# DLRM tower on one Trainium2 core: the feature buffer held slot by slot instead of sample by sample

## The chip, the cores and the metric

The kernel runs on 1 core of one Trainium2 chip. The metric is device microseconds of one execution. The kernel before took 442.05 us as the median of 3 runs (440.2 to 443.69). A change of about 1% is what such a measurement can tell from none.

The engines are called PE (TensorE; PEld is its weight loads), DVE (VectorE), ACT (ScalarE), POOL (GpSimd) and SP (SyncE). SBUF is the working memory, PSUM the memory that PE writes its results to.

## The reference

For each of 2048 samples there are 27 feature vectors of 128 floats: the dense one and one looked up in each of 26 tables (1,000 to 125,000 rows). All pairs of the 27 are multiplied (351 dot products), joined to the dense vector, and go through three layers.

```
e = stack([tbl_f[ids[:, f]] for f in range(26)], axis=1)        # 2048 x 26 x 128
combined = concatenate([dense[:, None, :], e], axis=1)          # 2048 x 27 x 128
inter = einsum('bfd,bgd->bfg', combined, combined)              # 2048 x 27 x 27
z = concatenate([dense, inter[:, iu, ju]], axis=1)              # 128 + 351 columns
h = concatenate([z, dense], axis=1)                             # 607 columns
h = maximum(h @ W_top1 + b_top1, 0)                             # 512
h = maximum(h @ W_top2 + b_top2, 0)                             # 256
y = h @ W_top3                                                  # 1
```

All of it is float32.

## The kernel before

The 2048 samples are worked on in 8 pairs of tiles, a tile being 128 samples (in the code `i` counts pairs, `u` is 0 or 1 for the tile within the pair). Each tile needs its 27 feature vectors transposed, the 128 numbers of a vector along the partitions, in `feat[:, u]`. The 27 vectors are called slots, and they come by three ways:

- Slot 0, the dense vector, is loaded for a whole pair by SP into `staged`.
- Seven tables of 1,000 rows (slots 1 to 7) are kept in SBUF as `parts`. DVE makes one-hot matrices of the ids (L632, eight instructions for each table and pair, from ids that L620 converts), PE multiplies them with `parts` (L414), and ACT keeps the result in `staged` (L832), again for a whole pair. In the last pair two of these seven are fetched instead (`late_rows`, L650).
- The other 19 tables (slots 8 to 26) are fetched by POOL with one indirect DMA for each slot and tile (L339), 128 rows at a time: 304 gathers, and four for `late_rows`. Six groups of 4, 4, 4, 4, 2 and 1 slots are transposed by PE into one of two banks of `turn_ps` (L377), and DVE copies each group into `feat` (L665); ACT does so for the very first tile (L826).

DVE copies a tile's eight staged slots from `staged` into `feat` with one instruction (L658), 1024 elements in each partition. 16 such copies are made.

Once a tile's slots are all in `feat`, PE multiplies them in four blocks of 32 samples (L393): per sample one weight load of the sample's 32 slots (27 and five of zeros) and one matmul with its 27 slots. Each float32 matmul is two instructions in the trace, so a block is 64. Four samples lie side by side in the four column groups of the array, 32 columns each. ACT copies a block out of `gram_ps` (L818), DVE transposes and picks the diagonals (L672 to L678), PE transposes these (L404), DVE places them in `zt` (L683), and the layers follow (L427, L429, L446; L838 on ACT; L715 and L717 on DVE).

The order on each engine is written out by hand, with semaphores between the engines. A loop runs over pairs 1 to 5; pair 0, pair 6 and pair 7 are written out. In the loop PE takes tile 0's four blocks, among them the transposes of tile 1's rows, then tile 1's blocks, among them the next pair's picks and transposes. POOL's list is nothing but gathers. A group's gather waits until PE has turned the next group of the tile that held the same buffer a pair earlier. In the very first pair the gathers wait for their ids alone.

In `feat` the sample is the outer and the slot the inner axis: the 32 slots of one sample stand side by side in 128 bytes, and the matmuls read them so, while every copy into `feat` writes single floats 128 bytes apart. The half `feat[:, 1]` also serves as staging for the seven tables before the first tile is placed in it.

Of the kernel before, what the change touches and what calls it, by code (L numbers as in the profile page):

```python
# [20 lines left out]
F32 = mybir.dt.float32  # L21
# [7 lines left out]
P = 128  # L29
# [7 lines left out]
F = len(SLOTS)  # L37
# [4 lines left out]
SUB = 32  # L42
# [3 lines left out]
CR = ROWS // CHUNKS  # L46
# [5 lines left out]
NL = len(LATE)  # L52
NE = NS - NL
NF = len(FETCHED)
S0 = 1 + NS
# [14 lines left out]
def group_turn(i, u, g):  # L70

    if isinstance(i, int) and i == 0:
        return SKIPPED + u * NG + g
    return i * (2 * TURNS) + (u * TURNS + (g + 1 if g else 0))
# [7 lines left out]
def turn_bank(u, g, first):  # L82

    return group_turn(0, u, g) % BANKS if first else (u * TURNS + (g + 1 if g else 0)) % BANKS
# [22 lines left out]
def tower(nc, dense_t, ids_fetched, ids_selected, tables, w1_pairs, w1_dense, w2, w3, b1, b2, out):  # L107
# [9 lines left out]
    with ExitStack() as ctx:  # L117
        def sb(name, shape, dt):
            return ctx.enter_context(nc.sbuf_tensor(name, shape, dt))
# [4 lines left out]
        def sem(name):  # L124
            return ctx.enter_context(nc.semaphore(name))
# [18 lines left out]
        ids_s = sb("ids_s", [CR, NS, N], F16)  # L144
        onehot = sb("onehot", [CR, RING, CHUNKS, N], F32R)
        staged = sb("staged", [P, S0, N], F32)
        feat = sb("feat", [P, 2, P, SUB], F32)

        gram = sb("gram", [P, 2, F, SUB], F32)
        z = sb("z", [P, 2, F + K_MAX, SUB], F32)  # L150
# [5 lines left out]
        y = sb("y", [P, B // P], F32)  # L156
        yt = sb("yt", [B // P, P], F32)

        staging = feat[0:CR, 1, :, :].rearrange("p s f -> p (s f)")
        tables_s = [staging[:, k * ROW:(k + 1) * ROW] for k in range(STAGES)]  # L160
        leading = [z[0:CR, :, :, :].rearrange("p u g f -> p (u g f)")[:, k * ROW:(k + 1) * ROW]
                   for k in range(2)]
# [28 lines left out]
        feat_zero = sem("feat_zero")  # L191
# [27 lines left out]
        def columns(half):  # L219
            return slice(0, N) if half is None else slice(half * P, (half + 1) * P)  # L220
# [148 lines left out]
        def _(pe):  # L369
# [11 lines left out]
            def gram_blocks(i, u, c, last=False):  # L381

                if c == 0:

                    pe.wait_ge(turn_taken, group_turn(i, u, NG - 1) + (BANKS + 1))
                    pe.wait_ge(staged_taken, i * 2 + (u + 1))
                    if last:
                        pe.wait_ge(late_taken, u + 1)
                pe.wait_ge(gram_taken, i * (2 * GRAMS) + (u * GRAMS + c + 1))
                for k in range(GB):  # L390
                    for s in range(QUADS):
                        sample = (c * GB + k) * QUADS + s
                        m = pe.matmul(gram_ps[s * SUB:(s + 1) * SUB, c % 2, k * F:(k + 1) * F],  # L393
                                      feat[:, u, sample, :], feat[:, u, sample, 0:F],
                                      start=True, stop=True)
                m.then_inc(grammed, 1)

# [79 lines left out]
            def pair(i, before_last=False):  # L477

                gram_blocks(i, 0, 0)  # L480
                gram_blocks(i, 0, 1)
                turn_rows(i, 1, 0)
# [133 lines left out]
        def _(dve):  # L616
# [30 lines left out]
            def place_late(u):  # L647

                dve.wait_ge(late_turned, u + 1)
                dve.tensor_copy(feat[:, u, :, S0 - NL:S0].rearrange("d p s -> d s p"),  # L650
                                pick_bank[:, 0:NL * P].rearrange("d (s p) -> d s p", p=P)).then_inc(late_taken, 1)

            def place_staged(i, u, last=False):

                slots = S0 - NL if last else S0
                dve.wait_ge(pick_taken, i * NS + (slots))
                dve.wait_ge(staged_in, i * 16 + 16)
                dve.tensor_copy(feat[:, u, :, 0:slots].rearrange("d p s -> d s p"),  # L658
                                staged[:, 0:slots, u * P:(u + 1) * P]).then_inc(staged_taken, 1)

            def place_rows(i, u, g, first=False):

                a, b = GROUPS[g]
                dve.wait_ge(turned, group_turn(i, u, g) + (rows_free + 1))
                dve.tensor_copy(feat[:, u, :, a:b].rearrange("d p s -> d s p"),  # L665
                                turn_ps[:, turn_bank(u, g, first), 0:(b - a) * P]
                                .rearrange("d (s p) -> d s p", p=P)).then_inc(turn_taken, 1)

# [17 lines left out]
                    .then_inc(turn_taken, 1)  # L686

            dve.sem_inc(turn_taken, BANKS + SKIPPED)
            dve.memset(feat[:, 0, :, F:SUB], 0.0).then_inc(feat_zero, 1)
            for u in range(2):  # L690

                dve.memset(gram[:, u, :, :], 0.0).then_inc(z_done, 1)
# [14 lines left out]
            dve.wait_ge(onehot_done, NS)  # L707
            convert_ids(1)
            place_staged(0, 0)
            dve.memset(feat[:, 1, :, F:SUB], 0.0).then_inc(feat_zero, 1)  # L710

            def score(i, u, ps=mlp_ps):

# [97 lines left out]
        @block.scalar  # L811
        def _(act):
            def keep_grams(i, u, c):

                if c == 0:
                    act.wait_ge(z_done, i * 2 + (u + 1))
                act.wait_ge(grammed, i * (2 * GRAMS) + (u * GRAMS + c + 1))
                act.activation(gram[:, u, :, c * GB:(c + 1) * GB].rearrange("p g j -> p j g"),  # L818
                               gram_ps[:, c % 2, 0:GB * F].rearrange("p (j g) -> p j g", j=GB),
                               ACT.Copy).then_inc(gram_taken, 1)  # L820

            def place_first_rows(g):

                a, b = GROUPS[g]
                act.wait_ge(turned, group_turn(0, 0, g) + (rows_free + 1))
                act.activation(feat[:, 0, :, a:b].rearrange("d p s -> d s p"),  # L826
                               turn_ps[:, turn_bank(0, g, True), 0:(b - a) * P]
                               .rearrange("d (s p) -> d s p", p=P), ACT.Copy).then_inc(turn_taken, 1)

            def keep_pick(i, o):  # L830
                act.wait_ge(picked, i * NS + (o + 1))
                act.activation(staged[:, 1 + o, :], pick_ps, ACT.Copy).then_inc(pick_taken, 1)  # L832

            def keep_hidden(i, n, ps=mlp_ps, half=None):

                x = columns(half)
                act.wait_ge(hidden, i * C1 + (n + 1 + (C1 if half == 1 else 0)))
                act.activation(h1[:, n, x], ps[:, x], ACT.Relu, bias=b1s[:, n:n + 1]).then_inc(hidden_taken, 1)  # L838

            def make_high(o, cut):  # L840
                act.wait_ge(leading_done, o + 1)
                act.activation(parts[:, o, 0, :], cut, ACT.Copy).then_inc(high_done, 1)  # L842

            act.sem_inc(gram_taken, 2)
            act.sem_inc(pick_taken, 1)
            for o in range(NS):
                make_high(o, leading[o % 2])
                if o > 0:
                    keep_pick(0, o - 1)
                    place_first_rows(o - 1)  # L850
            keep_pick(0, NS - 1)

            def pair(i, before_last=False):

                keep_grams(i, 0, 0)
                keep_grams(i, 0, 1)
                keep_grams(i, 0, 2)
                keep_hidden(i - 1, 0)
                keep_grams(i, 0, 3)
                keep_hidden(i - 1, 1)  # L860
                act.wait_ge(staged_taken, i * 2 + 2)
                keep_pick(i + 1, 0)
                keep_hidden(i - 1, 2)
                keep_pick(i + 1, 1)
                keep_hidden(i - 1, 3)
                keep_grams(i, 1, 0)
                keep_pick(i + 1, 2)
                keep_grams(i, 1, 1)
                keep_pick(i + 1, 3)
                keep_grams(i, 1, 2)  # L870
                keep_pick(i + 1, 4)
                keep_grams(i, 1, 3)
                if not before_last:
                    keep_pick(i + 1, 5)
                    keep_pick(i + 1, 6)

            keep_grams(0, 0, 0)
            keep_grams(0, 0, 1)
            act.wait_ge(staged_taken, 2)
            keep_pick(1, 0)  # L880
            keep_grams(0, 0, 2)
            keep_pick(1, 1)
            keep_grams(0, 0, 3)
            keep_pick(1, 2)
            keep_pick(1, 3)
            keep_pick(1, 4)
            keep_grams(0, 1, 0)
            keep_grams(0, 1, 1)
            keep_pick(1, 5)
            keep_grams(0, 1, 2)  # L890
            keep_pick(1, 6)
            keep_grams(0, 1, 3)
            act.wait_ge(mlp_in, 80)
            with act.Fori(1, NP - 2) as i:
                pair(i)
            pair(NP - 2, before_last=True)

            i = NP - 1
            for c in range(GRAMS):
                keep_grams(i, 0, c)  # L900
            for n in range(C1):
                keep_hidden(i - 1, n, ps=pick_ps if n % 2 else mlp_ps)
            for c in range(GRAMS):
                keep_grams(i, 1, c)
            for half in range(2):
                for n in range(C1):
                    keep_hidden(i, n, ps=pick_ps if (n + half) % 2 else mlp_ps, half=half)
# [31 lines left out]
```

## Time and profile before

| | |
|---|---|
| median of 3 runs | 442.05 us |
| the profiled execution's own time | 442.8 us |
| its span | 440.9 us |
| mean granted TensorE clock | 0.911 |
| busy: PE, PEld, DVE, ACT, POOL | 323.1, 282.9, 270.1, 85.8, 317.9 us |
| gathers (L339) | 308, from 2.6 us to 418.6 us |
| copies into feat from PSUM (L665, DVE) | 90, 78.9 us |
| copies into feat from staged (L658, DVE) | 16, 17.8 us |
| interaction matmuls (L393) | 4096 instructions, in 64 blocks |

The span is what the trace holds, from the first to the last instruction; the execution's own time is 1.9 us longer. Busy times of different engines overlap, so they don't add up to the span. A group of instructions has a mean time for one; with that alone nothing is said of whether anyone waits for it. The waits tell that: each has the engine that stood idle and what ended its idle time ("issue" is time in which it waited for nothing that the profile shows). Ends of matmuls are modelled in the trace, so the pace of PE is read from the starts.

### The profile page before, as it was taken

To read this page: it belongs to the slowest core of one execution; us is meant where nothing else is said; L and a number is where in the kernel's file an instruction comes from. 1 tells how busy PE (TensorE), PEld (TensorE's weight loads), DVE (VectorE), ACT (ScalarE), POOL (GpSimd) and SP (SyncE) were. 2 spreads that over 40 slices of the span, in tenths; PEclk is the share of its full clock that TensorE was granted. 3 is DMA by queue.
4 is the path that set the end of the run, shared out by engine and by line. 5 is a ranking of instruction groups with operands and counts; after the bars stand their busy time and mean duration, and the time that the engine had idled before them with its cause. 6 is when DMAs were issued, how large, how long until landed. Compare 5 with 4: busy or idle time off the path is not lost.

```text
span 440.9 us, 13722 instructions
## 1 busy us (share of the span) xinstructions
PE 323.1 (73%) x5733; PEld 282.9 (64%) x5733; DVE 270.1 (61%) x681; ACT 85.8 (19%) x168; POOL 317.9 (72%) x315
## 2 busy tenths in 40 slices
PE   0055569846977986797869886598859877957787
PEld 0055458735867875786758765597649776946676
DVE  3077758916952894479735993379816883456342
ACT  2035312201220221112111221022112112102121
POOL 6777748777777777777777777777777877777700
PEclk9998869976996999699979999699979989868999
DMA  4754525364254224622263223622253222221200
GB/s 107 122 173 154 149 62 144 101 105 107 62 96 104 55 60 79 116 55 54 55 112 82 55 60 74 118 58 54 55 111 83 53 61 66 57 52 53 65 9 2
DMA packets 24128, 35.69 MB, mean 81 GB/s; under 512 B 7858, under 2 KB 17690, under 8 KB 24100
## 3 DMA queue, kind: packets, MB, share of 16 engines
q0 software_dynamic: 9856, 20.20, 22.4%
q1 hardware_dynamic: 14244, 15.06, 11.8%
q8 instruction: 23, 0.38, 0.4%
q14 instruction: 5, 0.04, 0.0%
HBM read 35.24 MB, written 0.01 MB: 80 GB/s over the span
## 4 chain that ended last, share of the span: by engine, by line
POOL 41%; DMA 16%; PE 16%; issue 16%; DVE 5%; SPq 3%; POOLq 1%; ACT 0%; DVEq 0%; ACTq 0%
POOL rows L339 40%; DMA rows<-tbl,idx 7%; PE pick_ps L414 6%; DMA ids_b<-ids_selected 6%; DMA feat<-tbl 4%; PE gram_ps L393 2%; PE turn_ps L377 2%; SPq L242 2%; DVE onehot L632 2%; PE mlp_ps L446 2%; PE mlp_ps L427 1%; POOL late_rows L339 1%; PE pick_ps L446 1%; PE pick_ps L427 1%; SPq L227 1%
## 5 line engine op out<-in xcount | busy, mean ns | idle before, releaser
L339 POOL DMA_INDIRECT rows<-tbl,idx x304 | 313.3, 1031 | 98.7 <-issue 88.7
L665 DVE COPY feat<-turn_ps 128x512 f32<-128x512 f32 (+1 forms) x90 | 77.8, 877 | 121.1 <-PE turn_ps L377 120.4
L414 PE MATMUL pick_ps<-onehot,parts 125*128 125x256 f32 x864 | 128.8, 308 | 26.2 <-DVE onehot L632 14.1
L414 PEld LDWEIGHTS pick_ps<-onehot,parts 125*128 125x128 f32 x864 | 118.7, 213 | 31.2 <-issue 25.6
L377 PE MATMUL turn_ps<-ident,rows 128*128 128x128 f32 x304 | 55.8, 303 | 74.4 <-DMA rows<-tbl,idx 73.7
L632 DVE TENSOR_SCALAR onehot<-ids_s 125x256 fp32r<-125x256 f16 x432 | 99.0, 300 | 0.7
L377 PEld LDWEIGHTS turn_ps<-ident,rows 128*128 128x128 f32 x304 | 37.7, 152 | 84.7 <-issue 48.3
L393 PEld LDWEIGHTS gram_ps<-feat 128*32 128x32 f32 x4096 | 49.3, 117 | 23.1 <-issue 18.7
L393 PE MATMUL gram_ps<-feat 128*32 128x27 f32 x4096 | 58.2, 202 | 7.6 <-issue 5.7
L818 ACT ACTIVATE gram<-gram_ps 128x216 f32<-128x216 f32 x64 | 35.9, 561 | 141.5 <-PE gram_ps L393 141.3
L427 PE MATMUL mlp_ps<-zt,w1z 117*128 117x256 f32 (+1 forms) x180 | 43.7, 380 | 6.4 <-DVE zt L683 5.8
L832 ACT ACTIVATE staged<-pick_ps 128x256 f32<-128x256 f32 x54 | 20.6, 382 | 111.5 <-PE pick_ps L414 111.5
L427 PEld LDWEIGHTS mlp_ps<-zt,w1z 117*128 117x128 f32 x180 | 31.9, 197 | 10.3 <-issue 7.1
L446 PE MATMUL mlp_ps<-w2s,h 128*128 128x256 f32 x112 | 27.9, 394 | 0.0
L838 ACT ACTIVATE h<-mlp_ps,b1s 128x256 f32<-128x256 f32 (+1 forms) x30 | 13.8, 460 | 53.4 <-PE mlp_ps L429 53.4
L446 PEld LDWEIGHTS mlp_ps<-w2s,h 128*128 128x128 f32 x112 | 21.6, 203 | 2.6
L672 DVE STREAM_TRANSPOSE z<-gram 128x864 f32<-128x864 f32 x16 | 16.9, 1054 | 4.2 <-ACT gram L818 4.2
L620 DVE TENSOR_SCALAR ids_s<-ids_b,row_id 125x1792 f16<-125x1792 int32 x8 | 9.0, 1130 | 16.6 <-DMA ids_b<-ids_selected 16.6
L658 DVE COPY feat<-staged 128x1024 f32<-128x1024 f32 (+1 forms) x16 | 17.8, 1110 | 0.0
L429 PE MATMUL mlp_ps<-zt,w1d 128*128 128x256 f32 (+1 forms) x60 | 17.1, 366 | 0.0
L842 ACT ACTIVATE parts<-z 125x1024 fp32r<-125x1024 f32 x7 | 7.4, 1058 | 35.6 <-DVE z L639 35.6
L683 DVE COPY zt<-turn_ps 117x384 f32<-117x384 f32 x16 | 13.5, 843 | 1.1 <-PE turn_ps L404 1.1
(39 smaller groups left out, 123.0 us busy)
## 6 DMA issues: line engine op xcount, KB each, us to landing
ids_b<-ids_selected SPq DMA_DIRECT2D x8, 875.0 KB
rows<-tbl,idx POOLq DMA_INDIRECT x304, 2.6
feat<-tbl SPq DMA_DIRECT2D x7, 500.0 KB
staged<-dense_t SPq DMA_DIRECT2D x8, 128.0 KB
zt<-dense_t SPq DMA_DIRECT2D x8, 128.0 KB, 2.3
w1z<-w_pairs SPq DMA_DIRECT2D x3, 234.0 KB
w1ab<-w_dense SPq DMA_DIRECT2D x2, 256.0 KB, 3.6
w2s<-w SPq DMA_DIRECT2D x2, 256.0 KB
```

What stands on the lines that cost most here:

```text
L339: pool.indirect_dma_start(to, None, tables[table], bass.IndirectOffsetOnAxis(ap=idx[:, u, n:n + 1], axis=0))\
L377: t = pe.transpose(turn_ps[:, bank, (s - a) * P:(s - a + 1) * P], rows[:, u, s - S0, :], ident[:, :])
L393: m = pe.matmul(gram_ps[s * SUB:(s + 1) * SUB, c % 2, k * F:(k + 1) * F], feat[:, u, sample, :], feat[:, u, sample, 0:F], start=True, stop ...
L414: m = pe.matmul(pick_ps, parts[:, o, q, c * D:(c + 1) * D], onehot[:, o % RING, c, :], start=(c == 0 and q == 0), stop=(c == CHUNKS - 1 an ...
L427: pe.matmul(ps[:, x], w1z[:, c, n * P:(n + 1) * P], zt[0:ZK, c, x], start=(c == 0), stop=False)
L429: pe.matmul(ps[:, x], w1d[:, n * P:(n + 1) * P], zt[:, ZC, x], start=False, stop=True).then_inc(hidden, 1)
L446: m = pe.matmul(ps, h1[:, c, u * P:(u + 1) * P], w2s[:, c, :], start=(c == 0), stop=(c == C1 - 1))
L632: t = dve.tensor_scalar(onehot[:, o % RING, c, :], ids_s[:, o, :], float(c), None, ALU.is_equal)
L658: dve.tensor_copy(feat[:, u, :, 0:slots].rearrange("d p s -> d s p"), staged[:, 0:slots, u * P:(u + 1) * P]).then_inc(staged_taken, 1)
L665: dve.tensor_copy(feat[:, u, :, a:b].rearrange("d p s -> d s p"), turn_ps[:, turn_bank(u, g, first), 0:(b - a) * P] .rearrange("d (s p) -> ...
L818: act.activation(gram[:, u, :, c * GB:(c + 1) * GB].rearrange("p g j -> p j g"), gram_ps[:, c % 2, 0:GB * F].rearrange("p (j g) -> p j g", ...
L832: act.activation(staged[:, 1 + o, :], pick_ps, ACT.Copy).then_inc(pick_taken, 1)
```

## The change

`feat` turns its two free axes round. It was `[P, 2, P, SUB]`, (half, sample, slot), and is now `[P, 2, SUB, P]`, (half, slot, sample). The size and the place of the buffer stay. A copy of slots a to b now writes (b - a) x 128 floats in one contiguous run. A sample's 32 slots stand 128 floats apart, 512 bytes, and both operands of the interaction matmuls are read with that step. The zeros of the five unused slots are one contiguous run of 640 floats. The table staging is a flat view of the same bytes as before.

```
-        feat = sb("feat", [P, 2, P, SUB], F32)
+        feat = sb("feat", [P, 2, SUB, P], F32)
...
-        staging = feat[0:CR, 1, :, :].rearrange("p s f -> p (s f)")
+        staging = feat[0:CR, 1, :, :].rearrange("p f s -> p (f s)")
...
-                                      feat[:, u, sample, :], feat[:, u, sample, 0:F],
+                                      feat[:, u, :, sample], feat[:, u, 0:F, sample],
...
-                dve.tensor_copy(feat[:, u, :, S0 - NL:S0].rearrange("d p s -> d s p"),
+                dve.tensor_copy(feat[:, u, S0 - NL:S0, :],
...
-                dve.tensor_copy(feat[:, u, :, 0:slots].rearrange("d p s -> d s p"),
+                dve.tensor_copy(feat[:, u, 0:slots, :],
                                 staged[:, 0:slots, u * P:(u + 1) * P]).then_inc(staged_taken, 1)
...
-                dve.tensor_copy(feat[:, u, :, a:b].rearrange("d p s -> d s p"),
+                dve.tensor_copy(feat[:, u, a:b, :],
                                 turn_ps[:, turn_bank(u, g, first), 0:(b - a) * P]
                                 .rearrange("d (s p) -> d s p", p=P)).then_inc(turn_taken, 1)
...
-            dve.memset(feat[:, 0, :, F:SUB], 0.0).then_inc(feat_zero, 1)
+            dve.memset(feat[:, 0, F:SUB, :], 0.0).then_inc(feat_zero, 1)
...
-            dve.memset(feat[:, 1, :, F:SUB], 0.0).then_inc(feat_zero, 1)
+            dve.memset(feat[:, 1, F:SUB, :], 0.0).then_inc(feat_zero, 1)
...
-                act.activation(feat[:, 0, :, a:b].rearrange("d p s -> d s p"),
+                act.activation(feat[:, 0, a:b, :],
                                turn_ps[:, turn_bank(0, g, True), 0:(b - a) * P]
                                .rearrange("d (s p) -> d s p", p=P), ACT.Copy).then_inc(turn_taken, 1)
```

No instruction is added, removed or moved, on any engine, and no semaphore changes; only the shapes that the copies and memsets write are others. DVE's list at the start of the loop over pairs, where a group from PSUM, the pairs of the tile before, the staged slots and the ids follow each other (a shape such as 128x8x128 is partitions, then the runs that are written; ISA is a wait):

```order
 L786 UNCONDITIONAL_BRANCH
 L786 ISA
-L665 COPY feat<-turn_ps 128x4x128
+L665 COPY feat<-turn_ps 128x512
 L681 ISA
 L683 COPY zt<-turn_ps 117x3x4x32
 L656 ISA
 L657 ISA
-L658 COPY feat<-staged 128x8x128
+L658 COPY feat<-staged 128x1024
 L619 ISA
 L620 TENSOR_SCALAR ids_s<-ids_b,row_id 125x1792
```

Everything stands where it stood; what was four or eight runs with a step is one run.

## Rows read from the trace of the kernel before

**Rows 1.** The page's first part: busy us of each engine, share of the span, instructions.
```profile
PE 323.1 (73%) x5733; PEld 282.9 (64%) x5733; DVE 270.1 (61%) x681; ACT 85.8 (19%) x168; POOL 317.9 (72%) x315
```

**Rows 2.** Waits, whole span: who waited for what, us in total, times, longest us.
```profile
DVE feat L665 <- PE turn_ps L377: 120.4, 50, 11.1
...
POOL rows L339 <- issue: 88.7, 291, 0.3
PE turn_ps L377 <- DMA rows<-tbl,idx: 73.7, 28, 12.2
...
POOL rows L339 <- DMA idx<-ids_fetched: 6.7, 2, 5.6
...
POOL rows L339 <- PE turn_ps L377: 3.4, 11, 0.3
```

**Rows 3.** The gathers' line: duration ns shortest/median/longest, first and last start us.
```profile
L339 POOL DMA_INDIRECT rows<-tbl,idx x304: 940/944/3867, 2.6 to 417.7; - x152
```

**Rows 4.** Windows, two pairs: length; busy us (count) of PE, PEld, DVE, ACT, POOL; granted clock.
```profile
206.60:255.90 49.30, 40.42 (x717) 34.78 (x717) 32.86 (x87) 9.09 (x20) 37.72 (x38) 0.93 0.34 74
255.90:305.30 49.40, 37.25 (x647) 32.18 (x646) 31.00 (x79) 8.12 (x18) 38.13 (x38) 0.93 0.32 72
```

**Rows 5.** Timeline, POOL and DVE, 197 to 205 us: start, us, instruction [idle before].
```profile
197.45 1.29 POOL L339 DMA_INDIRECT rows<-tbl,idx  x1 [0.30 <-issue]
...
201.26 1.02 DVE L665 COPY feat<-turn_ps 128x512 f32<-128x512 f32 x1
201.55 0.94 POOL L339 DMA_INDIRECT rows<-tbl,idx  x1 [0.30 <-issue]
...
202.79 2.18 POOL L339 DMA_INDIRECT rows<-tbl,idx  x1 [0.30 <-issue]
202.81 1.08 DVE L658 COPY feat<-staged 128x1024 f32<-128x1024 f32 x1
...
203.73 1.12 DVE L620 TENSOR_SCALAR ids_s<-ids_b,row_id 125x1792 f16<-125x1792 int32 x1
```

**Rows 6.** Lines L658 and L639: duration ns shortest/median/longest, first and last start us.
```profile
L658 DVE COPY feat<-staged x16: 908/1088/1291, 61.3 to 398.2; 128x1024 f32<-128x1024 f32 x14, 128x768 f32<-128x768 f32 x2
...
L639 DVE TENSOR_SCALAR z<-feat x7: 693/694/811, 8.3 to 51.3; 125x1024 uint32<-125x1024 uint32 x7
```

**Rows 7.** Timeline, POOL, the gather that ran beside the first L620 (from 21.51 us).
```profile
21.32 1.46 POOL L339 DMA_INDIRECT rows<-tbl,idx  x1 [0.30 <-issue]
```

**Rows 8.** Groups of instructions by shape: count, busy us, mean ns of one.
```profile
L665 DVE COPY feat<-turn_ps 128x512 f32<-128x512 f32 x60 | 64.1, 1069 | 95.2 <-PE turn_ps L377 94.7
...
L715 DVE TENSOR_TENSOR h<-mlp_ps,b2s 128x256 f32<-128x256 f32 x14 | 5.8, 412 | 3.3 <-PE mlp_ps L446 3.3
L665 DVE COPY feat<-turn_ps 128x128 f32<-128x128 f32 x15 | 5.7, 379 | 16.1 <-PE turn_ps L377 16.0
```

**Rows 9.** Chain that ended last, 421 to 426 us: start us, us, what.
```profile
421.28 0.38 DVE feat L665
...
423.86 1.62 issue
425.48 0.83 PE gram_ps L393 x55
```

**Rows 10.** Timeline, POOL and DVE, 67 to 75 us.
```profile
67.48 3.31 DVE L632 TENSOR_SCALAR onehot<-ids_s 125x256 fp32r<-125x256 f16 x16
67.58 3.34 POOL L339 DMA_INDIRECT rows<-tbl,idx  x1 [0.30 <-issue]
...
71.22 3.87 POOL L339 DMA_INDIRECT rows<-tbl,idx  x1 [0.31 <-issue]
```

**Rows 11.** Timeline, POOL and DVE, 210 to 215 us.
```profile
210.89 3.64 DVE L632 TENSOR_SCALAR onehot<-ids_s 125x256 fp32r<-125x256 f16 x16
...
212.99 1.02 POOL L339 DMA_INDIRECT rows<-tbl,idx  x1 [0.30 <-issue]
```

**Rows 12.** Timeline, weight loads of one block of interaction matmuls.
```profile
200.89 0.65 PEld L393 LDWEIGHTS gram_ps<-feat 128*32 128x32 f32 x64
```

## The prediction

> **What bounds the kernel now.** I read the busy shares first [rows 1]. No engine is full: PE 73%, POOL 72%, DVE 61%. So the question is which of them never waits, and the waits say it [rows 2]. POOL lost 6.7 us to its index loads and 3.4 us in eleven pauses put down to PE, which is 0.3 us each and no more than the ordinary pause between two gathers. All the rest, 88.7 us in 291 pieces, is those ordinary pauses. DVE by contrast waited 120.4 us for PE's transposes, and PE 73.7 us for rows to land: both run behind the gathers. A gather takes 0.94 us when nothing disturbs it, but one took 3.87 [rows 3]. Undisturbed, the 308 gathers (304 and four late ones) with their pauses would be 308 x (0.944 + 0.30) = 383 us. POOL's busy time is 317.9 us [rows 1]; less 308 x 0.944 = 290.8 and about 1 us of set-up this leaves **26 us of stretched gathers**. 383 + 6.7 + 26 = 416 is the time from the first gather (2.6) to the end of the last (417.7 + 0.9) [rows 3]. Then comes a tail of 22.3 us to the end of the span at 440.9. Three things can move that end: the stretching, the tail, or PE growing until gathers wait for it.
>
> PE has room. In two consecutive pairs of sample tiles, of 49.3 and 49.4 us, it was busy for 40.4 and 37.3 us [rows 4]: 8.9 and 12.1 us of each are free.
>
> **What stretches a gather.** The copy of the staged slots (L658) runs from 202.81 to 203.89, the id conversion (L620) from 203.73 to 204.85, and the gather begun at 202.79 lasts 2.18 us, to 204.97. A copy from PSUM (L665, from 201.26) does nothing of the kind: the gather beside it takes 0.94 [rows 5]. Beside or just behind each of the 16 copies of L658 lies one gather that is too long, and these 16 are together 9.7 us over 0.94: nine by 0.13 to 0.41, with the copy alone (as the 1.29 of [rows 5]), seven by 0.68 to 1.24, where L620 or another copy follows at once. The ends fit one reading: a gather that is held goes on when DVE's SBUF-to-SBUF work ends, here 0.12 us after L620. The Trainium skill ("SBUF — State Buffer", Who interferes with whom) has it so: a copy within SBUF in a two-port mode holds a port pair that it shares with GpSimd for the whole instruction, and whoever comes second waits. The trace agrees, with the 2.18 us above.
>
> **The change part by part.**
>
> 1. *L658, 16 copies, whole lines.* Now 1088 ns in the median for 1024 elements. The row nearest to the new form is L639, SBUF to SBUF, 1024 contiguous elements: 694 ns [rows 6]. So each copy holds POOL for 0.39 us less. Thirteen of the gathers have 0.35 us or more to give back: 13 x 0.37 = 4.8; the other three (the first, and two at copies of 768 elements) have 0.5 in all. Of 5.3 I take **-5.0 us**, as gathers shift against the copies and will now and then meet them worse. Bounds: 0 if the contiguous form is not faster; -7.5 if the seven long ones keep only what L620 cost alone (0.52 us, a gather of 1.46 [rows 7]) or less: 9.7 less 2.2.
>
> 2. *L665, 90 copies from PSUM.* 128 and 512 elements take 379 and 1069 ns, 1.8 ns for each further element, so 256 about 609. L715 reads 256 contiguous elements of PSUM and writes them contiguously in 412 ns [rows 8], 0.19 us less; twice that off 512 elements gives near 680. That is 60 x 0.39 + 15 x 0.19 + 15 x 0.10 = 28 us less DVE work, and nearly all of it buys nothing: DVE waits behind PE there, and PE behind the landing of rows [rows 2]. What it shortens on the path is the last one-slot copy, 0.38 us, ahead of the last interaction matmuls [rows 9]: **-0.1**. The ACT copies L826 and the memsets lie in the first stage, which runs beside POOL's free-running first 38 gathers: 0. If PE were behind instead of waiting, the 28 us would count in part, and that would help.
>
> 3. *The stretched gathers at 67 and 71 us.* They took 3.34 and 3.87 us, the first beside a train of sixteen one-hot writes (L632, 3.31 us), the second beside another such train: 5.3 us in two events [rows 10]. Another train of sixteen leaves a gather at 1.02 [rows 11]. The difference lies in where a gather starts against the train. The L658 and L665 copies ahead of these trains all get shorter, so the phase is drawn anew, and of 54 trains of eight or sixteen only these two were hit. I charge half of one event back: **-1.3**. Bounds: -5.3, or +3 with one more.
>
> 4. *The interaction matmuls (L393) read feat with a step of 512 bytes,* the stationary operand (32 columns) and the moving one (27) alike. No row shows a strided PE read. A block of 64 instructions starts over 0.65 us now [rows 12], so some 8.7 ns apart; as four column groups work side by side, that is 35 ns for one group's weight load and matmul. Below: no change; a gain has no cause, since no column is saved. Above: DVE's price for an element in a line of its own, 1.8 ns [rows 8], so (32 + 27) x 1.8 = 106 ns against 35, three times. I take half as much again, 0.28 us a block, because the rows nearest in kind, the same copy within SBUF in lines of its own and in whole ones (1088 against 694 [rows 6]), differ by a factor of 1.6. In the loop that is 8 x 0.28 = 2.3 us per pair, out of the 8.9 to 12.1 that PE has free: hidden under its wait for rows, and without that cover 2.3 us a pair. In the tail all four blocks of the last tile lie on the path, from 421.66 to 426.31: 4 x 0.28 = **+1.1**. A pause of 1.62 us in their midst, which waits for nothing shown [rows 9], may swallow part.
>
> Sum: -5.0 - 0.1 - 1.3 + 1.1 = -5.3. Against the profiled execution (442.8 us, span 440.9) this gives 437.5; that execution stands 0.75 us over 442.05, the median of the three runs, from which it gives 436.8. I forecast **436.8**.
>
> **The rivals.**
>
> *A. The strided read makes PE the bound (slower).* This needs an element to cost more than 1.8 ns, or the four column groups to read no longer side by side. PE decides once its growth passes what is free, 8.9 us in the fuller pair [rows 4]: 8 blocks x 1.1 us, a block of some 1.75 us, about three times now. At four times (+1.65 a block, +13.2 a pair, 4.3 beyond the room) seven pairs give +30 us. Less what the clock returns: its mean is 0.93 there [rows 4], so between 2.4 and 1.2 GHz it stood low for 14% of a pair, and never low would give back 3.4 us a pair, 24 in all. Tail +6.6, gathers -6. Together +7: **449**, and 473 if the clock returns nothing. For it: every element lies in a line of its own, and that costs DVE. Against: the eight blocks are a small part of PE's 40 busy us now, so it takes a large factor. Chance 0.13.
>
> The Trainium skill ("Advanced Engine Details and Errata", SBUF Cachelines) speaks against this change: lines are 16 bytes, and going to a different line with each access is penalised. For DVE's writes the trace agrees (1069 ns for the 512 elements of L665). For PE no row here shows it.
>
> *B. PE pays what DVE pays, three times, and just keeps up.* +1.15 us a block: 9.2 a pair, nearly all of its room; tail +4.6, of which the pause may hide 1.6. -6.4 + 4.6 = -1.8: **440.3**. For it: rows of another engine only. Chance 0.17.
>
> *C. POOL gains little.* The shorter copies meet the gathers in a worse phase, or long stretches as in part 3 come back at other trains: -2 instead of -5, +1.5 instead of -1.3, tail +1.1: **442.6**. For it: every stretch hangs on where a gather starts. Against: in part 1 the held gathers end with DVE's work, which ends earlier in any phase. Chance 0.15.
>
> **How the numbers follow.** The forecast case has 0.55, with its own range of 433.5 to 439.5 (part 1 from -7.5 to -3, part 3 from -4 to 0, part 4 from 0 to 1.1). Over all cases the range is **433 to 445**; outside lie most of A and some 0.06 below. One per cent of 442 is 4.4 us, about what a measurement here can tell from no change. Faster means under 437.6: two thirds of the forecast case and a little of the others, 0.42. Slower means over 446.5: A and a little of C, 0.14. The rest, 0.44, is the same.
>
> **What would show it.** L658 near 0.69 us and L665 near 0.68 for 512 elements; gathers beside L658 alone at 0.94 to 1.0, those with L620 behind it 0.4 less than now; POOL's busy time near 312; at most one gather over 3 us; the weight loads of a block of L393 spread over about 0.9 us instead of 0.65; DVE's busy time down by some 35 us. I am wrong if a block takes over 1.7 us, if POOL's waits for PE pass 0.3 us each, or if L658 keeps its 1.09 us.

## The result: 12% slower, with PE's strided reads holding instructions of other engines

The changed kernel takes 495.56 us (median of 4 runs, 492.85 to 499.71); the kernel before took 441.55 us over its 4. The ratio is 1.125, 95% interval 1.119 to 1.130: 54 us slower. The forecast was 436.8 us, range 433 to 445, with 0.14 for slower. It was wrong in sign and size.

The profiled execution of the changed kernel took 492.85 us, its span is 490.7 us (440.9 before). First the page's busy times and PE's clock row, then the waits of POOL in the whole span (us in total, times, longest), then the lines of the gathers and the interaction matmuls (duration in ns: shortest/median/longest).

```profile
PE 416.6 (85%) x5733; PEld 380.8 (78%) x5733; DVE 345.6 (70%) x681; ACT 112.7 (23%) x168; POOL 365.5 (74%) x315
...
POOL rows L339 <- issue: 90.2, 296, 0.3
...
POOL rows L339 <- DMA idx<-ids_fetched: 6.5, 2, 5.4
...
POOL rows L339 <- PE turn_ps L377: 1.8, 6, 0.3
...
L339 POOL DMA_INDIRECT rows<-tbl,idx x304: 940/947/5163, 2.6 to 465.1; - x152
...
L393 PEld LDWEIGHTS gram_ps<-feat x4096: 131/252/630, 62.2 to 475.8; 128*32 128x32 f32 x196
```

Every engine is busier, against [rows 1], though none has one instruction more. That is the first sign: the instructions themselves got longer, and on DVE and ACT that is so although their code only got cheaper. POOL still waits for nobody (compare [rows 2]). Its last gather starts at 465.1 instead of 417.7 [rows 3]: **47.4 of the 49.8 us of span are gathers that last longer**, and the longest now takes 5.16 us. The median gather, 947 ns, is as before; some are stretched a lot: nine take over 3 us, where two did. If I split the 308 gathers by whether they run beside a block of interaction matmuls, those beside none are 16.6 us over 0.944 us each (14.8 before), and those beside one 57.4 us (11.6 before).

Where the stretching happens is plain in the timeline (start us, us, instruction, idle before). These rows are the changed kernel from 246 to 256 us.

```profile
246.87 4.06 DVE L632 TENSOR_SCALAR onehot<-ids_s 125x256 fp32r<-125x256 f16 x8
...
247.41 3.63 POOL L339 DMA_INDIRECT rows<-tbl,idx  x1 [0.30 <-issue]
...
248.06 2.65 PE L393 MATMUL gram_ps<-feat 128*32 128x27 f32 x64
248.17 2.63 ACT L838 ACTIVATE h<-mlp_ps,b1s 128x256 f32<-128x256 f32 x1 [1.68 <-PE mlp_ps L429]
...
252.60 2.91 POOL L339 DMA_INDIRECT rows<-tbl,idx  x1 [0.30 <-issue]
...
253.12 2.59 PEld L393 LDWEIGHTS gram_ps<-feat 128*32 128x32 f32 x64 [0.17 <-issue]
253.12 2.70 PE L393 MATMUL gram_ps<-feat 128*32 128x27 f32 x64
253.23 2.73 DVE L665 COPY feat<-turn_ps 128x512 f32<-128x512 f32 x1 [2.30 <-PE turn_ps L377]
```

A block of 64 takes 2.65 us instead of under 1. And instructions of ACT and DVE that run beside it end with it: ACT's L838 runs from 248.17 to 250.80 (a mean of 0.47 us before), the block to 250.71. DVE's L665 goes from 253.23 to 255.96, the block to 255.82; where no block runs, the same copy takes 0.69. Eight one-hot writes take 4.06 us instead of 1.8. A gather of 0.94 takes 3.63 or 2.91. L838 reads PSUM and writes `h1`, L632 writes `onehot`, so it is not about `feat`.

Not every instruction is held. All twelve of L838 that begin 0.11 us after a block's first weight load take 2.01 to 2.63 us. But L818, which copies the block before out of PSUM and begins some 0.5 us after one, keeps its 0.53 us in nine of twelve cases, and takes at most 1.09. And of the 111 gathers beside a block, 68 are less than 0.16 us over 0.944. Here is such a gather, beside a copy that is held:

```profile
258.55 2.47 PE L393 MATMUL gram_ps<-feat 128*32 128x27 f32 x64
258.66 2.33 DVE L665 COPY feat<-turn_ps 128x512 f32<-128x512 f32 x1 [0.22 <-PE turn_ps L377]
259.64 0.94 POOL L339 DMA_INDIRECT rows<-tbl,idx  x1 [0.30 <-issue]
```

The gather of 247.41 shows one way to POOL: it ends at 251.04, 0.33 us after the block but 0.11 after the one-hot writes (246.87 + 4.06 = 250.93). That is the distance at which the gather of [rows 5] ended behind L620. So PE holds DVE, and what DVE copies or converts within SBUF (L632, L658, L620), held, holds POOL. Of the 57.4 us, 36.5 fall on the 30 gathers that overlap one of these three; eight of them end some 0.12 us behind one. The other 20.9 us fall on gathers with none of the three beside them, such as the one of 252.60, which has only L665's copy out of PSUM there: that part does not come by this way. Which gathers are caught and which are spared, the rows do not tell.

### The profile page after: what moved, and what is told of

It is laid out like the page before. It is cut to its first block, busy times and chain, and to the rows that moved or that the text cites. A ratio compares the mean times of both kernels' runs of the same rounds, so it can differ in the third digit from the quotient of the medians.

```text
span 490.7 us, 13722 instructions
## 1 busy us (share of the span) xinstructions
PE 416.6 (85%) x5733; PEld 380.8 (78%) x5733; DVE 345.6 (70%) x681; ACT 112.7 (23%) x168; POOL 365.5 (74%) x315
## 4 chain that ended last, share of the span: by engine, by line
PE 31%; POOL 27%; DMA 18%; issue 12%; DVE 8%; SPq 2%; POOLq 1%; DVEq 0%; ACT 0%
POOL rows L339 26%; PE pick_ps L414 9%; PE gram_ps L393 9%; DMA rows<-tbl,idx 8%; DMA idx<-ids_fetched 6%; PE mlp_ps L427 5%; DMA feat<-tbl 4%; DVE z L672 3%; PE turn_ps L377 3%; SPq L242 2%; PE mlp_ps L446 2%; PE mlp_ps L429 2%; DVE onehot L632 1%; DVE z L673 1%; PE pick_ps L446 1%
## 5 line engine op out<-in xcount | busy, mean ns | idle before, releaser
L339 POOL DMA_INDIRECT rows<-tbl,idx x304 | 360.8, 1187 | 98.5 <-issue 90.2
L393 PEld LDWEIGHTS gram_ps<-feat 128*32 128x32 f32 x4096 | 148.1, 261 | 16.4 <-issue 14.8
L393 PE MATMUL gram_ps<-feat 128*32 128x27 f32 x4096 | 153.9, 310 | 2.9 <-issue 2.4
L665 DVE COPY feat<-turn_ps 128x512 f32<-128x512 f32 (+1 forms) x90 | 89.7, 1007 | 94.3 <-PE turn_ps L377 94.3
L414 PE MATMUL pick_ps<-onehot,parts 125*128 125x256 f32 x864 | 127.5, 306 | 22.6 <-DVE onehot L632 13.7
L632 DVE TENSOR_SCALAR onehot<-ids_s 125x256 fp32r<-125x256 f16 x432 | 120.4, 379 | 0.7
L818 ACT ACTIVATE gram<-gram_ps 128x216 f32<-128x216 f32 x64 | 36.6, 572 | 170.9 <-PE gram_ps L393 170.2
L427 PE MATMUL mlp_ps<-zt,w1z 117*128 117x256 f32 (+1 forms) x180 | 47.0, 402 | 6.8 <-DVE zt L683 5.1
L838 ACT ACTIVATE h<-mlp_ps,b1s 128x256 f32<-128x256 f32 (+1 forms) x30 | 36.3, 1209 | 55.7 <-PE mlp_ps L429 55.7
L427 PEld LDWEIGHTS mlp_ps<-zt,w1z 117*128 117x128 f32 x180 | 33.4, 206 | 11.3 <-issue 7.5
L672 DVE STREAM_TRANSPOSE z<-gram 128x864 f32<-128x864 f32 x16 | 36.0, 2251 | 1.0 <-ACT gram L818 1.0
L683 DVE COPY zt<-turn_ps 117x384 f32<-117x384 f32 x16 | 21.0, 1310 | 1.3 <-PE turn_ps L404 1.3
L620 DVE TENSOR_SCALAR ids_s<-ids_b,row_id 125x1792 f16<-125x1792 int32 x8 | 9.2, 1144 | 15.8 <-DMA ids_b<-ids_selected 15.8
L429 PE MATMUL mlp_ps<-zt,w1d 128*128 128x256 f32 (+1 forms) x60 | 18.9, 399 | 0.0
L717 DVE SCALAR_TENSOR_TENSOR h2w<-h,w3s 128x256 f32<-128x256 f32 x16 | 17.0, 1060 | 1.5
L673 DVE STREAM_TRANSPOSE z<-gram 128x416 f32<-128x416 f32 x16 | 16.5, 1031 | 0.0
```

Of the source, the lines that this page charges most:

```text
L339: pool.indirect_dma_start(to, None, tables[table], bass.IndirectOffsetOnAxis(ap=idx[:, u, n:n + 1], axis=0))\
L414: m = pe.matmul(pick_ps, parts[:, o, q, c * D:(c + 1) * D], onehot[:, o % RING, c, :], start=(c == 0 and q == 0), stop=(c == CHUNKS - 1 an ...
L427: pe.matmul(ps[:, x], w1z[:, c, n * P:(n + 1) * P], zt[0:ZK, c, x], start=(c == 0), stop=False)
L429: pe.matmul(ps[:, x], w1d[:, n * P:(n + 1) * P], zt[:, ZC, x], start=False, stop=True).then_inc(hidden, 1)
L632: t = dve.tensor_scalar(onehot[:, o % RING, c, :], ids_s[:, o, :], float(c), None, ALU.is_equal)
L665: dve.tensor_copy(feat[:, u, a:b, :], turn_ps[:, turn_bank(u, g, first), 0:(b - a) * P] .rearrange("d (s p) -> d s p", p=P)).then_inc(turn ...
```

## The experiments

All compute the reference unless it is said that they don't. "Block" is the time from the first to the last weight load's start among the 64 of a block, median over the 64 blocks of the profiled execution, with the shortest of the 64 in brackets; it was 0.75 us before (0.53) and is 2.13 us (1.54) in the changed kernel. The clock is not what parts the two figures: 51 of the changed kernel's blocks ran at 2.4 GHz throughout, and they take 1.54 to 2.85 us, 2.12 in the median. The eight shortest follow another block directly; why they are shorter stays open. (In kernels with an added line or two the line numbers behind it are higher by as much: L665 is L667 in experiment 1.)

### 1. The copies without the strided reads

```
+                flat = feat[:, u, :, :].rearrange("d f s -> d (f s)")
...
-                                      feat[:, u, :, sample], feat[:, u, 0:F, sample],
+                                      flat[:, sample * SUB:(sample + 1) * SUB],
+                                      flat[:, sample * SUB:sample * SUB + F],
```

> The changed kernel with its contiguous copies, but the interaction matmuls read the same buffer contiguously, sample times 32 floats, as before the change; the products are of the wrong numbers, their count and shapes are the same. It prices the copies alone. Theory R (all of the loss is the strided read): the time falls from 495.6 to 435 to 439 us, under the kernel before (441.6), a block of weight loads spreads over 0.65 us again, and gathers beside L658 alone are back at 0.94 to 1.0. Rival W (the contiguous copies themselves hurt, by holding the gathers at a worse moment or more often): 445 us or more, with gathers over 1.5 us beside copies.

Measured: 436.42 us, ratio to before 0.987 (0.980 to 0.995); block 0.77 us (0.53), busy in blocks 59.6 us as before (58.2). The copies are what the forecast took them for: L665 0.69 us for 512 elements, L658 0.68. All of the loss, and more, is the read. Its line of gathers (ns shortest/median/longest):

```profile
L339 POOL DMA_INDIRECT rows<-tbl,idx x304: 941/947/1962, 2.8 to 407.3; - x152
```

### 2 and 3. One operand strided at a time

The same kernel with only the stationary operand as `feat[:, u, :, sample]`, or only the moving one as `feat[:, u, 0:F, sample]`, the other contiguous; the products are of the wrong numbers.

> Only the stationary operand (32 columns) is read with the step of 512 bytes, the moving one contiguously; the products are of the wrong numbers. If the price is one per strided element, the stationary operand bears 32/59 of it: block 1.6 us, time about 465 us. If only the weight load pays (it reads a column per cycle, the matmul only one in two): block 2.4 us, time near 495. If only the matmul pays: block 0.65 us, time near 437.

> The reverse: only the moving operand (27 columns) is strided. Price per element: block 1.45 us, time about 462 us. Only the weight load pays: block 0.65 us, near 437. Only the matmul pays: block 2.4 us, near 495. And on the blocking of other engines: if a DVE, ACT or POOL instruction that starts in a block still ends with the block, the moving read is enough to hold them.

Measured: stationary strided 465.08 us (ratio 1.052, 1.040 to 1.064), block 1.50 us; moving strided 459.02 us (1.038, 1.030 to 1.047), block 1.19 us. Over experiment 1 that is 28.7 us for 32 columns and 22.6 us for 27, 0.90 and 0.84 us a column; the shortest block grows by 0.61 and 0.51 us, 19 ns a column in both. So both operands pay. That fits a price by the element, though 32 and 27 lie too close together to show it. (The block's length was expected at 1.6 and 1.45 us, and came out lower for the moving one.) Together they make 51 of the 59 us between experiment 1 and the change. In both kernels instructions of other engines are held: the longest L665 of 512 elements takes 1.80 and 1.64 us, gathers up to 3.5 and 3.9. Here the gathers are reached through DVE alone: those beside a block that overlap L632, L658 or L620 are 32.0 and 29.3 us over 0.944 each, the others, 62 and 54 of them, 0.5 and 1.4.

### 4. A step of 528 bytes instead of 512

```
-        feat = sb("feat", [P, 2, SUB, P], F32)
+        feat = sb("feat", [P, 2, SUB, 132], F32)
```

and `0:P` on the sample axis wherever it is written.

> The changed kernel with rows of 132 floats, so a step of 528 bytes instead of 512; everything else as changed, and it computes the reference. Theory L (each element in a line of its own is what costs, whatever the step): block 2.4 us, 490 to 500 us, as the change. Rival B (the step of 512 bytes meets the same part of the memory with every element, and that costs and holds the others): block near 0.65 to 1.0 us, nobody held to the end of a block, 434 to 441 us.

Measured: 437.92 us, ratio 0.989 (0.982 to 0.996); block 0.95 us (0.93). Sixteen bytes more take away 57.6 us. From its timeline:

```profile
246.43 0.69 DVE L665 COPY feat<-turn_ps 128x512 f32<-128x512 f32 x1 [0.20 <-PE turn_ps L377]
...
249.92 1.02 POOL L339 DMA_INDIRECT rows<-tbl,idx  x1 [0.30 <-issue]
249.97 1.21 PE L393 MATMUL gram_ps<-feat 128*32 128x27 f32 x64
250.08 0.47 ACT L838 ACTIVATE h<-mlp_ps,b1s 128x256 f32<-128x256 f32 x1 [1.48 <-PE mlp_ps L429]
```

L838 beside a block is back at 0.47 and the gather at 1.02, though each element still stands in a 16-byte line of its own. So there are two costs. An element in its own line costs PE time: 0.93 us for the shortest block against 0.53, a factor of 1.76. Held engines need something else, which 512 bytes has and 528 has not.

### 5. PE as slow, but reading contiguously

To part "PE is slow" from "PE holds the others", the interaction matmuls of experiment 1 get 146 moving columns instead of 27 (the products are of the wrong numbers).

> Contiguous reads, but each interaction matmul has 146 moving columns instead of 27, so that a block of PE work takes as long as with the step of 512 bytes (about 2.1 us from its first to its last start); the products are of the wrong numbers. Theory H (the step of 512 bytes costs mainly because other engines' instructions are held while such a block runs, gathers among them): nobody is held, DVE's 512-element copies stay at 0.69 us, no more gathers over 2.4 us than before, and the time is 440 to 460 us, clearly under 495. Rival P (PE is simply full and everything follows it): 485 us or more.

Measured: 439.60 us, ratio 0.999 (0.995 to 1.002), just under the 440 to 460 expected. Blocks are 1.79 us long, not quite the 2.13 aimed at, but PE is busy for 384 us of a span of 435.9, 88% against 85% in the changed kernel, and its mean clock is 0.973. First the page's busy times, then rows of its timeline, then the gathers' line:

```profile
PE 384.4 (88%) x5733; PEld 345.3 (79%) x5733; DVE 246.0 (56%) x681; ACT 83.6 (19%) x168; POOL 308.1 (71%) x315
...
202.44 2.19 PE L395 MATMUL gram_ps<-feat 128*32 128x146 f32 x64
202.55 0.47 ACT L840 ACTIVATE h<-mlp_ps,b1s 128x256 f32<-128x256 f32 x1 [1.33 <-PE mlp_ps L431]
203.11 1.03 POOL L339 DMA_INDIRECT rows<-tbl,idx  x1 [0.30 <-issue]
...
L339 POOL DMA_INDIRECT rows<-tbl,idx x304: 940/945/1956, 2.6 to 407.8; - x152
```

The block is 2.19 us long here, and beside it ACT takes 0.47 us (the line has moved to L840) and the gather 1.03. No gather passes 1.96 us. The slowness of PE alone thus costs 3 us over experiment 1 by the medians. The two were measured on different chips; by their ratios to the kernel before on the same chip (0.999 and 0.987) it is 5 us. The blocks hold some 22 us less work than the step of 512 bytes gave them (64 x 0.34). So most of the 59 us goes with the holding; the kernel in which PE is as slow as in the change, and holds nobody, was not run.

### 6 to 12. Which steps hold the others

`feat` as `[P, 2, P // K, SUB, K]`: K samples side by side, so the reads have a step of 4K bytes and the copies write runs of K floats.

```
-        feat = sb("feat", [P, 2, SUB, P], F32)
+        feat = sb("feat", [P, 2, P // K, SUB, K], F32)
...
-                                      feat[:, u, :, sample], feat[:, u, 0:F, sample],
+                                      feat[:, u, sample // K, :, sample % K],
+                                      feat[:, u, sample // K, 0:F, sample % K],
...
-                dve.tensor_copy(feat[:, u, a:b, :],
+                dve.tensor_copy(feat[:, u, :, a:b, :].rearrange("d b s j -> d s b j"),
```

> Layout in which two samples stand side by side and the slots follow each other every 8 bytes; computes the reference. Copies write runs of two floats, the matmuls read with a step of 8 bytes. If two elements in a 16-byte line are enough for both sides (the rule that the Trainium skill gives, Advanced Engine Details and Errata, SBUF Cachelines): L665 near 0.69 us for 512 elements, block 0.53 us at full clock, and 434 to 438 us, a little under the kernel with a step of 528 bytes. If only whole lines are fast for the copies: L665 stays near 1.07 us and the time at 440 to 443.

> Four samples side by side: runs of 16 bytes for the copies, a step of 16 bytes for the reads; computes the reference. Copies fast (0.69 us), reads each in a line of their own as with 528 bytes: block 0.95 us, nobody held, 436 to 440 us. If every step of 16 bytes and more that is a power of two is as bad as 512: block 2.1 us and 490 us.

> 64 samples side by side: a step of 256 bytes; computes the reference. If the memory is split by address bits in which 256 bytes still moves to another part: block between 0.95 and 1.3 us, 437 to 450 us. If 256 is as bad as 512: 490 us.

> Eight samples side by side, a step of 32 bytes. Theory S (the memory is split into a row of parts by low address bits, and a step that is a large power of two keeps meeting the same part; the part count is such that 256 bytes comes back to the same one): a step of 32 meets half of them, block 0.95 us as with 16, nobody held, 434 to 438 us. Rival G (only the number of different lines matters, and 528 bytes was lucky for another reason): block 2.1 us, 490.

> A step of 64 bytes. Theory S: a quarter of the parts; block 0.95 to 1.3 us, 435 to 450 us. If the parts are few (a row of 64 bytes), 64 is already as bad as 256: block 2.1 us, 490 to 500.

> A step of 128 bytes. Theory S with a row of 256 bytes: two parts only, block 1.2 to 1.8 us and some instructions held, 445 to 475 us. With a row of 128 bytes or less: as 256, 490 to 500 us. With one of 512 or more it would be near 440, but then 256 bytes should not have cost all that it did.

> The change with rows of 144 floats: a step of 576 bytes, 9 x 64. Theory S: it goes round the parts as a step of 64 does, so block and time agree with the kernel that has a step of 64 bytes, within 3 us. Rival G2 (any step of 512 bytes or more that is no power of two is harmless): as 528 bytes, 438 us, whatever 64 gives.

Measured, with the other kernels set in by step. Each ratio is to the kernel before on the same chip. The last columns come from the profiled executions: the block (shortest of the 64), PE's busy time in L393, the longest L665 of 512 elements, and the gathers' time over 0.944 us each.

| step of the reads | time us, ratio to before (95%) | block us | L393 us | longest L665 | gathers over |
|---|---|---|---|---|---|
| before: contiguous, strided copies | 441.6 | 0.53 | 58.2 | 1.18 | 26.4 |
| contiguous, wrong numbers (1) | 436.4, 0.987 (0.980-0.995) | 0.53 | 59.6 | 0.69 | 15.6 |
| 8 bytes | 435.3, 0.989 (0.985-0.994) | 0.53 | 59.4 | 0.71 | 16.8 |
| 16 | 435.0, 0.985 (0.981-0.990) | 0.93 | 76.5 | 0.69 | 17.2 |
| 32 | 435.4, 0.985 (0.977-0.994) | 0.99 | 81.3 | 0.70 | 16.4 |
| 64 | 437.1, 0.989 (0.979-0.999) | 1.06 | 88.1 | 0.72 | 18.3 |
| 128 | 448.1, 1.014 (1.004-1.024) | 1.22 | 111.0 | 1.26 | 30.9 |
| 256 | 500.7, 1.137 (1.129-1.145) | 1.59 | 153.7 | 3.26 | 80.8 |
| 512 (the change) | 495.6, 1.125 (1.119-1.130) | 1.54 | 153.9 | 3.12 | 73.9 |
| 528 | 437.9, 0.989 (0.982-0.996) | 0.93 | 76.6 | 0.70 | 20.9 |
| 576 = 9 x 64 | 435.4, 0.985 (0.971-0.999) | 1.09 | 87.8 | 0.71 | 15.7 |

The ratios of 8 to 64, 528 and 576 bytes overlap, so I can't rank these kernels. Two rows of L393 (PE) from the groups by shape, first with 64 bytes, then with 576 (count, busy us, mean ns of one, idle before):

```profile
L393 PE MATMUL gram_ps<-feat 128*32 128x27 f32 x4096 | 88.1, 241 | 6.2 <-issue 6.1
```

```profile
L393 PE MATMUL gram_ps<-feat 128*32 128x27 f32 x4096 | 87.8, 240 | 3.2 <-issue 3.1
```

and of the kernel with 256 bytes (its L659 and L666 are L658 and L665):

```profile
L393 PE MATMUL gram_ps<-feat 128*32 128x27 f32 x4096 | 153.7, 307 | 5.4 <-issue 4.7 <-DVE feat L659 0.4 <-DVE feat L666 0.2
```

## Why the prediction was wrong, by its steps

**What bounds the kernel: right.** POOL's gathers set the pace before and after; the end moved by the gathers' own lengths. Rival A's picture, PE full and gathers waiting for it, did not come: POOL's waits put down to PE are 1.8 us in all, none over 0.3. In one stretch of the changed kernel PE is nearly full, in the next it has room (windows: length, busy us of PE, PEld, DVE, ACT, POOL, clock):

```profile
250.00:306.00 56.00, 54.95 (x805) 50.56 (x802) 43.17 (x89) 14.16 (x22) 44.47 (x38) 0.97 0.30 69
306.00:362.00 56.00, 49.75 (x675) 45.80 (x673) 42.68 (x85) 12.60 (x18) 44.67 (x38) 0.94 0.28 63
```

38 gathers, one pair, now fill 56 us, where two pairs before took 49.3 and 49.4 each [rows 4]. So "PE has room" failed for a time: PE is busy for 98% of the first stretch, and still the gathers did not wait for it.

**Parts 1 and 2, the copies: right in size.** L658 was expected at 0.69 us and is at 0.68 to 0.70 in the median (experiment 1, the change); the gathers beside its 16 copies are 4.5 us over 0.944 each in experiment 1, 9.7 before, so the 5.0 charged came. L665 was expected near 0.68 for 512 elements and is at 0.69. Experiment 1 has them alone: their durations add up to 33.4 us less, where 34 had been worked out, but DVE's busy time, 244.6 us, is only 25.5 less than [rows 1]; neighbouring DVE instructions overlap (L658 and L620 in [rows 5] by 0.16 us), which busy time counts once.

**Part 3, the gathers of 3.3 and 3.9 us: charged too small.** The -1.3 was half of one event. Neither event came back in experiments 1 and 5, nor with 8, 16, 32, 64 or 576 bytes; with 528 there is one of 3.7 us. In experiment 1 the last gather starts at 407.3 instead of 417.7, 10.4 us earlier, against -5.0 and -5.3 for the locks and both events. Its time falls by 5.5 only: in that profile 25.6 us follow the last gather, 3.3 more than before. Rows of its chain that ended last show why (start us, us, what):

```profile
409.29 2.90 PE pick_ps L448 x8
...
418.92 1.28 PE pick_ps L429 x6
...
428.65 1.74 PE pick_ps L448 x8
```

Eight matmuls of the same shape take 2.90 us at 409 and 1.74 at 428; six of L429 (L427 before) take 1.28 here and 0.67 in the tail before. The granted clock is 0.58 of full from 409 to 412 us and 0.53 from 418.5 to 422, so mostly at its lower level of 1.2 GHz; in the tail before it was at 1.00. Why it fell in this execution and not in that I did not find out. So the medians show 5.5 us of the copies' gain and no more.

**Part 4, the strided read: this is the step that failed,** in its price to PE and, above all, in whom it charged. The bounds for one weight load and matmul were 35 to 106 ns in each column group, and 0.28 us a block was chosen. At 512 bytes a block takes 1.54 us at the least, which over 63 starts and four groups is 98 ns: near the upper bound, where rival B had put it. In the median it takes 2.13 us, 135 ns and beyond that bound; it grew by 1.4 us, five times what was charged, and passed the 1.7 us that the forecast named as a sign of being wrong. In the tail the four blocks took 7.12 us (4.65 before, with a pause of 1.62 that is gone): +2.5, where +1.1 was charged.

```profile
468.66 0.30 DVE feat L665
469.00 7.12 PE gram_ps L393 x174
```

With 528 bytes the shortest block grows by a factor of 1.76 and the median one, 0.95 after 0.75 us, by 1.27; the forecast took 1.5, and the whole kernel comes out at 437.9 where 436.8 was forecast. So the price was near that of the harmless steps, and the mistake lies in two assumptions. First, that the size of the step does not matter once each element has its own line. Second, that the read costs PE and no one else ("hidden under its wait for rows"). I costed an operand of PE on PE's queue alone; but the 64 blocks of some 2 us add 46 us to the gathers beside them (57.4 against 11.6), on the one engine without slack, partly through what DVE does within SBUF and partly without it. The forecast had the second link, DVE holding POOL, in its own reading of [rows 5]; the first, PE holding DVE, is what no term of it had. Rival B had PE's price in the shortest block and 440.3 us; what it lacked is the same, and its 9.2 us a pair were already a little more than the 8.9 that the fuller pair had free. Nor can 437.9 count for the sum: the two gathers of over 3 us that part 3 charged by half are both gone there, and one of 3.7 us has come elsewhere.

**The Trainium skill** was drawn on twice. The rule on cachelines ("Advanced Engine Details and Errata", SBUF Cachelines), that an access needs two hits on a 16-byte line to run at full rate, holds here for both sides: at 8 bytes, two floats in a line, the shortest block is at 0.53 us as with contiguous reads, and at 16 it is at 0.93; copies in runs of two floats take 0.69 us, like whole lines. It says why the copies got faster, and it spoke against the change; it explains 0.4 us of the 1.0 us that the shortest block grew, and none of the holding. The rule on the shared port ("SBUF — State Buffer", Who interferes with whom) holds for the copies of L658, as their gathers show: 9.7 us over before, 4.5 in experiment 1. The same section states that PE and ACT never wait on anyone. For ACT the trace disagrees: 2.63 us for L838 beside a block with a step of 512 bytes, 0.47 beside one with 528.

## What to carry to other kernels

Before changing a layout, look at what step every reader gets, and keep PE's operands off steps of 128, 256 and 512 bytes, above all the last two: four floats of padding a row (132 for 128) are enough here, and two to four neighbours side by side serve the copies and the matmuls both. When one engine paces a kernel, ask of each change on any other engine whether it can make that engine's instructions longer, and not only whether it can make it wait. And if all engines get busier with the same instructions, look for rows of different engines that end together or a fixed 0.12 us apart: they show who holds whom, here PE DVE and ACT, and DVE POOL.

The layouts with a step of 8 and of 16 bytes take 435.3 and 435.0 us, 1.1% and 1.5% under the kernel before, with intervals that leave out no change; 32 and 576 bytes are level with them.

## What the runs showed of the hardware that I had not expected

- 64 weight loads and matmuls on PE that read SBUF with a step of 256 or 512 bytes hold instructions of DVE and ACT that read PSUM and write SBUF: 0.69 us becomes up to 3.12 and 3.26 with 512 and 256 bytes (L665), 0.47 becomes 2.63 (L838), whatever tensor they write. But ACT's L818 of 0.53 us stays so in most cases.
- Gathers of 0.94 us take up to 5.16 us with a step of 512 bytes and 11.55 with 256. Much of it goes by DVE's copies and conversions within SBUF, which are held and hold them in turn; with 128 bytes, or one operand strided, nearly all (18.4 of 19.0 us, 32.0 of 32.5, 29.3 of 30.7).
- The same number of elements and lines costs PE 0.93, 0.99, 1.06, 1.22, 1.59 and 1.54 us in the shortest block at steps of 16, 32, 64, 128, 256 and 512 bytes, and 0.93 and 1.09 at 528 and 576.
- PE at 88% busy, its blocks lengthened by 1.0 us each in the median (0.77 to 1.79), left the time at 439.6 us, against 436.4 without: this kernel has PE time to spare, but none on POOL.
